# Twelve attention items in one list, and a joined state-space stage, in a four-layer tower on one core

### Which function is being tuned?

```python
# layer 2, first half: state-space layer, recurrence over the batch of one position
zg = einsum('tbd,ed->tbe', x, W_in) + b_in;  z, g = split(zg)
ga = sigmoid(g) * A;  bz = B * z
curr = ga * prev + bz                      # scan
h = h + layernorm(x + curr @ W_out + b_out, gamma, beta)      # x is layernorm(h)
# layer 2, second half
x = layernorm(h)
pooled = x.mean(axis=1)
route = softmax(gelu(pooled @ w1.T + b1) @ w2.T + b2)
idx_s, idx_t = argmax(route[:, :4]), argmax(route[:, 4:])      # one expert per sequence, for each kind
spatial  = attention(ln(x, norm_s) , weights of expert idx_s)              # 8 heads of 16
temporal = ln(x, norm_t) + causal_attention(ln(x, norm_t), weights of expert idx_t)
x = x + cross_attention(q from spatial, k and v from temporal)
```

### Which lines change?

The state-space layer, its norms, the pool and the router become one stage, state_space; its work is given chunk by chunk, without loops and without meetings inside. There is no third norm any more: l2_norm_again normalised the already normalised x, and its scale is now computed from the variance that the pool's norm has. With var' = var/(var+eps), it takes (var' + eps)^-0.5 times (var+eps)^-0.5 as ((1+eps) var + eps_twice)^-0.5, by one Ln and one Exp per chunk. Adding b_out and beta goes to GpSimd. The norms of this stage give TensorE no filler matmuls (stay_warm) any more. Spatial, temporal and cross attention become one stage, routed, over a list of twelve items. GRU_U goes from 16 to 32.

```diff
-GRU_U = 16
+GRU_U = 32
...
-        gsig, scanned, with_in = [ar.take(CH), ar.take(CH)], ar.take(TOK), ar.take(TOK)
+        gsig, scanned, with_in = [ar.take(CH) for _ in range(NCH)], ar.take(TOK), ar.take(TOK)
+        h_beta = ar.take(TOK)
...
+        def state_tensor(pe):
...
+            l2_norm.mean(pe, 0)
+            l2_norm.mean(pe, 1)
+            l2_norm.mean(pe, 2)
+            l2_norm.variance(pe, 0)
+            l2_norm.mean(pe, 3)
+            l2_norm.variance(pe, 1)
+            l2_norm.variance(pe, 2)
+            inputs(0)
+            l2_norm.variance(pe, 3)
+            for c in range(1, NCH):
+                inputs(c)
+            for c in range(NCH):
+                mm(pe, f"out{c}", f"y{c}", [f"scanned{c}"], [(W("l2_out"), part(scanned, c))])
+                if c:
+                    l2_out.mean(pe, c - 1)
...
+            for c in range(NCH):
+                pool_norm.mean(pe, c)
+                if c:
+                    variance(c - 1)
+            variance(NCH - 1)
+            route_tensor(pe)
...
+        def state_vector(v):
...
+            for c in range(NCH):
+                l2_norm.apply(v, c)
+            for c in range(NCH):
+                bz_of(c)
+                if c:
+                    ga_of(c - 1)
+            ga_of(NCH - 1)
...
+            v.tensor_tensor_scan(hscan, ga, bz, 0.0, ALU.mult, ALU.add).then_inc(*did("scan"))
...
+            out(0)
+            out(1)
+            l2_out.centre(v, 0)
...
+            add(0)
+            add(1)
+            pool_norm.centre(v, 0)
+            add(2)
+            pool_norm.centre(v, 1)
+            add(3)
+            pool_norm.centre(v, 2)
+            pool_norm.apply(v, 0)
+            pool_norm.centre(v, 3)
+            pooled(0)
+            for c in range(1, NCH):
+                pool_norm.apply(v, c)
+                pooled(c)
...
+            again(0)
+            again(1)
+            route_vector(v)
+            again(2)
+            again(3)
...
+        def state_scalar(a):
...
+            def twice(c):
+                a.wait_ge(*last())
+                a.activation(part(xa, c), bank("scalar", f"pn.var{c}"), ACT.Ln, scale=1.0 + EPS, bias=C("eps_twice")).then_inc(*did(f"pn.twice{c}"))
+                a.wait_ge(*last())
+                a.activation(part(xa, c), part(xa, c), ACT.Exp, scale=-0.5, bias=C("zero")).then_inc(*did(f"pn.outer{c}"))
...
+            for c in range(NCH):
+                twice(c)
+            route_scalar(a)
+
+        def state_gpsimd(g):
+            for c in range(NCH):
+                g.wait_ge(*after(f"ln.n{c}"))
+                g.tensor_scalar(part(with_in, c), part(ln2, c), W("l2_b_out"), None, ALU.add).then_inc(*did(f"x{c}"))
+            for c in range(NCH):
+                g.tensor_scalar(part(h_beta, c), part(h, c), W("l2_beta"), None, ALU.add).then_inc(*did(f"h_beta{c}"))
...
+        ITEMS = [(in_space, 0), (in_time, 0), (in_space, 1), (in_time, 1), (None, 0), (in_space, 2), (in_time, 2), (None, 1),
+                 (in_space, 3), (in_time, 3), (None, 2), (None, 3)]
+        NI = len(ITEMS)
...
+        def routed_tensor(pe):
...
+            inputs(0)
+            ps = fill(pe, "a0.v", "a0.vt")
+            for e in range(E2):
+                value(0, ps, e)
+            scores(0)
+            inputs(1)
+            for i in range(NI):
+                if i + 1 < NI - 1:
+                    scores(i + 1)
+                turn_tensor(pe, f"a{i}", soft[i % 2].s)
+                if i + 1 < NI - 1:
+                    ps = fill(pe, f"a{i + 1}.v", f"a{i + 1}.vt")
+                for e in range(E2):
+                    if i + 1 < NI - 1:
+                        value(i + 1, ps, e)
+                    heads(i, e)
+                if i + 2 < NI - 1:
+                    inputs(i + 2)
+                project(i)
+                if i == NI - 3:
+                    inputs(NI - 1)
+                    ps = fill(pe, f"a{NI - 1}.v", f"a{NI - 1}.vt")
+                    value(NI - 1, ps, 0)
+                    scores(NI - 1)
...
+        def routed_vector(v):
...
+            for i in range(NI):
+                probs_vector(v, f"a{i}", soft[i % 2])
+                if i:
+                    store(i - 1)
+                if i + 1 < NI:
+                    scores(i + 1)
+                if i + 2 < NI:
+                    inputs(i + 2)
+                outputs(i)
+                if i + 1 < NI:
+                    values(i + 1)
+                if i + 2 < NI:
+                    query(i + 2)
+            store(NI - 1)
```

More of the change, by code:

```diff
@@ L291 @@
 STAGES = ["select", "l0_norm", "l0_attention", "gru_norm", "gru_input", "gru_start", "gru", "gru_output", "l1_norm",
-          "l1_attention", "experts", "l2_norm", "l2_input", "l2_scan", "l2_output",
-          "pool", "route", "l2_norm_again", "l2_spatial", "l2_temporal", "l2_cross", "tail"]
+          "l1_attention", "experts", "state_space",
+          "routed", "tail"]
 ENGINES = ("tensor", "vector", "scalar", "gpsimd")
@@ L476, in norm @@
             return tensor, vector, norm_scalar
[L478 to L501, removed]
         class Norm:
@@ L1945, in l2_input_vector @@
[L1945 to L2009, removed]
+        def pos_major(ap, c):
+            return ap.rearrange("p (t b) -> p b t", b=B)[:, c * CB:(c + 1) * CB, :]
         r_h, r_sel = keep.take(B), keep.take(8)
@@ new lines, in tower @@
+        in_time = Part(1, lambda e: W(f"tq_{e}"), lambda e: W(f"tk_{e}"), lambda e: W(f"tv_{e}"),
+                       W("tk_b"), lambda e: W(f"tp_{e}"), W("norm_t_w"), W("norm_t_b"), lambda hh: C("causal"))
+        ITEMS = [(in_space, 0), (in_time, 0), (in_space, 1), (in_time, 1), (None, 0), (in_space, 2), (in_time, 2), (None, 1),
+                 (in_space, 3), (in_time, 3), (None, 2), (None, 3)]
+        NI = len(ITEMS)
+        turn_of = [sum(p is not None for p, _ in ITEMS[:i]) for i in range(NI)]
@@ new lines, in tower, with inputs, project, scores @@
+        item_x = lambda i: masked_x[turn_of[i] % 3]
+        item_in = lambda i: att_in[turn_of[i] % 4]
+        item_of = {(p.n, c): i for i, (p, c) in enumerate(ITEMS) if p is not None}
+        def routed_tensor(pe):
+            def inputs(i):
+                part_, c = ITEMS[i]
+                if part_ is None:
+                    mm(pe, f"a{i}.q", f"a{i}.q_read", [f"stored{item_of[0, c]}"], [(W("cr_in", 0, D), part(spatial, c))])
+                    mm(pe, f"a{i}.k", f"a{i}.kx3", [f"stored{item_of[1, c]}"], [(W("cr_in", D, 2 * D), part(temporal, c))])
+                    return
+                for key, w, b, reader in (("q", part_.wq, None, "q_read"), ("k", part_.wk, part_.k_bias, "kx3")):
+                    ps = fill(pe, f"a{i}.{key}", f"a{i}.{reader}")
+                    if b is not None:
+                        pe.matmul(ps.rearrange("p (b t) -> p b t", t=T), b, part_.chosen(c), start=True, stop=False)
+                    for e in range(E2):
+                        pe.wait_ge(*after(f"ex{i}.{e}"))
+                        ins = pe.matmul(ps, w(e), part(item_x(i), e), start=b is None and e == 0, stop=e == E2 - 1)
+                    ins.then_inc(*did(f"a{i}.{key}"))
+            def project(i):
+                part_, c = ITEMS[i]
+                if part_ is None:
+                    mm(pe, f"y{i}", f"stored{i}", [f"a{i}.o_read"], [(W("cr_out"), heads_out[i % 2])])
+                    return
+                ps = fill(pe, f"y{i}", f"stored{i}")
+                for e in range(E2):
+                    pe.wait_ge(*after(f"exo{i}.{e}"))
+                    ins = pe.matmul(ps, part_.wo(e), part(item_x(i), e), start=e == 0, stop=e == E2 - 1)
+                ins.then_inc(*did(f"y{i}"))
+            def scores(i):
+                scores_tensor(pe, f"a{i}", pair[i % 2], ITEMS[i][0] is in_time)
+            def value(i, ps, e):
+                part_, c = ITEMS[i]
+                if part_ is None:
+                    if e == 0:
+                        pe.matmul(ps, W("cr_in", 2 * D, 3 * D), part(temporal, c), start=True, stop=True).then_inc(*did(f"a{i}.v"))
+                    return
+                ins = pe.matmul(ps, part_.wv(e), part(item_x(i), e), start=e == 0, stop=e == E2 - 1)
+                if e == E2 - 1:
+                    ins.then_inc(*did(f"a{i}.v"))
+            def heads(i, e):
+                heads_tensor(pe, f"a{i}", pair[i % 2], e * CB // 4, (e + 1) * CB // 4)
+            inputs(0)
[10 more added lines that the diff above has]
+                    ps = fill(pe, f"a{i + 1}.v", f"a{i + 1}.vt")
+                for e in range(E2):
+                    if i + 1 < NI - 1:
[9 more added lines that the diff above has]
+                    scores(NI - 1)
@@ new lines, in routed_vector, with inputs, query, outputs @@
+        def routed_vector(v):
+            def inputs(i):
+                part_, c = ITEMS[i]
+                if part_ is None:
+                    return
+                r = turn_of[i]
+                if r >= 3:
```

(66 more changed lines are left out.)

455 lines of the change are left out of this document (160 added, 295 removed).

### Where does the old version spend its time?

The page is one execution under the profiler, slowest core; times in us unless marked ns, Lnnn a source line. Parts: engine busy times, 40 slices in busy tenths (PEclk is TensorE's granted clock), DMA queues, the critical chain, the costliest instruction groups (busy, mean ns, idle before and its releaser), DMA issues.

```text
span 1278.4 us, 34959 instructions
## 1 busy us (share of the span) xinstructions
PE 984.5 (77%) x15196; PEld 578.8 (45%) x15196; DVE 669.6 (52%) x1156; ACT 498.2 (39%) x758; POOL 164.3 (13%) x125
## 2 busy tenths in 40 slices
PE   0198898848787767887799996557897897779777
PEld 0044454433565624554578973114344443333444
DVE  7234543635454536885742224564575585553754
ACT  0163542414322245884634532324211221644734
POOL 6500000000000001221261243000010010100210
PEclk9999999969998987998799997767998998899889
DMA  8140000000000000001524620000000000000001
GB/s 349 49 191 3 3 3 4 3 3 1 2 5 5 4 0 2 3 4 33 204 89 128 209 79 25 31 0 1 1 2 2 1 2 1 2 2 1 2 2 34
DMA packets 24710, 47.37 MB, mean 37 GB/s; under 512 B 2288, under 2 KB 19056, under 8 KB 22896
## 3 DMA queue, kind: packets, MB, share of 16 engines
q1 hardware_dynamic: 19776, 30.94, 6.7%
q0 software_dynamic: 4784, 14.20, 3.5%
HBM read 37.53 MB, written 7.60 MB: 35 GB/s over the span
## 4 chain that ended last, share of the span: by engine, by line
PE 57%; DVE 20%; ACT 12%; issue 6%; POOL 3%; DMA 1%; DVEq 0%; SPq 0%; ACTq 0%; POOLq 0%
PE psum L580 12%; PE psum L898 6%; PE psum L2128 4%; PE psum L1262 4%; PE psum L1575 3%; PE psum L1584 3%; PE psum L790 2%; PE psum L832 2%; PE psum L422 2%; PE psum L2135 2%; PE psum L987 2%; PE psum L737 2%; PE psum L1548 2%; POOL arena L1904 2%; PE psum L2155 2%
## 5 line engine op out<-in xcount | busy, mean ns | idle before, releaser
L774 POOL TENSOR_TENSOR att<-att,cs 128x1024 f32<-128x1024 f32 x14 | 26.5, 1894 | 773.3 <-DVE att L767 766.3
L580 PE MATMUL psum<-xa,wt 128*128 128x512 f32 (+1 forms) x208 | 107.0, 651 | 9.8 <-SPq L377 4.2
L898 PE MATMUL psum<-xa,wt 128*128 128x512 f32 x192 | 98.6, 628 | 8.5 <-DVE arena L1043 7.0
L1262 PE MATMUL psum<-att,wt 128*32 128x64 f32 x3072 | 58.3, 226 | 17.5 <-DVE att L1290 9.3
L580 PEld LDWEIGHTS psum<-xa,wt 128*128 128x128 f32 x208 | 40.0, 207 | 52.9 <-issue 37.9
L2128 PE MATMUL psum<-arena,wt 128*128 128x512 f32 x128 | 58.4, 599 | 5.4 <-DVE arena L2171 5.4
L1262 PEld LDWEIGHTS psum<-att,wt 128*32 128x32 f32 x3072 | 47.8, 113 | 28.9 <-DVE att L1290 14.5
L1283 ACT ACTIVATE att<-psum 128x128 f32<-128x128 f32 x96 | 26.6, 278 | 80.4 <-PE psum L1262 77.2
L1139 ACT ACTIVATE arena<-psum,cs 128x512 f32<-128x512 f32 x64 | 44.0, 687 | 30.2 <-PE psum L898 25.7
L580 PE MATMUL psum<-ln,wt 128*128 128x512 f32 (+1 forms) x80 | 43.3, 694 | 9.4 <-SPq L377 5.6
L673 PE MATMUL psum<-cs,arena 128*128 128x128 f32 x16 | 4.4, 432 | 58.1 <-DMA arena<-in_x,arena 58.1
(11 more groups left out here) (371 smaller groups left out, 2114.8 us busy)
## 6 DMA issues: line engine op xcount, KB each, us to landing
arena<-in_x SPq DMA_DIRECT2D x8, 1024.0 KB, 7.4
wt<-in_w SPq DMA_DIRECT2D x3, 2048.0 KB, 11.6
wt<-in_w SPq DMA_DIRECT2D x1, 3592.0 KB, 19.2
slots_in<-arena SPq DMA_DIRECT2D x1, 2432.0 KB, 10.3
slots_out<-arena SPq DMA_DIRECT2D x19, 128.0 KB, 1.9
arena<-slots_in SPq DMA_DIRECT2D x15, 128.0 KB, 4.3
wt<-in_w SPq DMA_DIRECT2D x1, 1792.0 KB, 9.6
out<-arena SPq DMA_DIRECT2D x4, 256.0 KB, 2.3
```

Of the source, the lines that this page charges most:

```text
L580: ins = pe.matmul(ps[0:m, 0:rhs.shape[-1]] if len(rhs.shape) == 2 else ps[0:m, :].rearrange("p (a b) -> p a b", b=rhs.shape[-1]), lhs, rhs ...
L774: g.tensor_tensor(at.vz.rearrange("p (n x d) -> p n x d", x=2, d=16), at.vt.rearrange("p (n d) -> p n d", d=16).unsqueeze(2).to_broadcast( ...
L898: pe.matmul(ps, W(name, f * P, (f + 1) * P), part(xa, c), start=True, stop=True).then_inc(*did(f"{name}{c}.{f}"))
L1262: ins = pe.matmul(banks[g, u][j:j + 32, m * B:(m + 1) * B], W(w, k * 256 + m * P + j, k * 256 + m * P + j + 32), src[:, k * B:(k + 1) * B] ...
```

### How fast was the old version?

| | before |
|---|---|
| median of three runs | 1275.5 us |
| the profiled execution, its own time | 1280.18 us |
| its span in the profile | 1278.4 us |
| TensorE busy | 984.5 us (77%) |
| VectorE busy | 669.6 us (52%) |
| ScalarE busy | 498.2 us (39%) |
| GpSimd busy | 164.3 us (13%) |
| mean granted TensorE clock | 0.907 |
| chain that ended last: TensorE, VectorE, ScalarE | 57%, 20%, 12% |

### Faster or slower?

The kernel now needs 2.9% less time.

The changed kernel takes 1237.38 us (median of four runs, 1234.78 to 1238.71), beside 1276.08 us for the kernel before (1268.55 to 1277.02). The ratio is 0.9707, with a 95% interval of 0.9666 to 0.9748: faster by 3%.

The account below looks back on a forecast made before the run. TensorE was taken to bound full spatial and temporal stages; chains of VectorE, ScalarE and small matmuls, cut by meetings, the part ahead. Savings 19 + 10 + 11 + 10 + 2 - 2, about 50 us, gave 1225 us, range 1204 to 1246.

Parts of the forecast that it names:

- Joining the input loop: State-space input loop: joined to the norm, its 18.20 us should become 8, saving 10.
- Output norm and pool norm: State-space layer, from the input loop to the pool's reduce: the chain overlaps both norms, about 11 us saved.
- The third norm: From the pool's reduce to the first attention item, 27 us: the norm's 13.00 go, 9 to 10 saved net.
- the extra Ln and Exp: Ahead of the first attention item: these ScalarE operations delay Gelu by 4 us.
- The low clock at the list's start: Start of the attention list: TensorE enters at the low clock without filler, 2 us lost.
- The list: Layer 2 attention as one list of twelve items: 236.7 us becomes 218, 19 saved.
- eight routed items: Spatial and temporal items of the attention list: they cost TensorE 156 us, at 19.5 us a chunk.
- 36 us of idle time: Attention list, beyond TensorE's products: 7 us of filling, 20 of draining and 9 of waits at cross items.
- the price of a cross item: Attention list: each of four cross items costs TensorE 6 to 7 us, 26 in all.
- this wait: Attention list: cross items leave TensorE too little cover, waiting for ScalarE's keys or VectorE's masks, 9 us.
- The GRU in one pass: GRU: one meeting fewer saves 1 to 2 us, a guess.
- The strongest way to slower: Attention list: cross items drop the clock to about 0.65, 182 us become 270, kernel near 1295; slower by over 1%: 0.03.

### Why was the prediction right or wrong?

**What was measured, and its main cause.** The change takes the kernel from 1276.1 to 1237.4 us; the prediction said 1225, with a range of 1204 to 1246, so the direction and the range held and the gain was 39 us where 51 had been forecast. The main cause is the joined state-space stage, which includes the dropped third norm. From the end of the experts to the first attention item the traces have 110.1 us before and 84.0 us after, and with the three separate attention stages put back 26.5 of the 39 us stayed (1250.5 us). These 26.5 hold the GRU's part too, 6.4 us in its place and 2.1 in the time of the kernel with its two passes back, so 20 to 24 us are left for the state-space stage. No run undid the joining by itself. The rest of the gain is the attention list, 13.1 us by the same run and 14.2 by its trace. VectorE's work in the state-space stretch fell by 7.6 us and the stretch by 26.1; TensorE is busy 196.6 us in the attention stages before and 195.3 in the list. So mostly idle time of engines that wait for each other went.

**Joining the input loop, forecast 10 us: right, 9.0.** VectorE had 7.54 us of work in 18.20 us; once chunk follows chunk without meetings it has 8.47 in 9.40. The forecast for that part was 8 us. Its products with A take 1.00 and 1.08 us beside a working GpSimd, where they took 0.66 before.

**Output norm and pool norm, forecast about 11 us: mis-sized, 7.2.** The overlap of adding and pooling is there: from the first scaled output to the pool's last reduce 25.1 us became 16.8. The part before it did not shrink at all. From the end of the scan to the last centred chunk it took 11.0 us before and takes 12.1 now. TensorE comes to it from 12.24 us of idling (10.05 before) and its first four products take 3.75 us, where two take 1.02 a little later, so the clock is low. It gives its products and means in turn, and VectorE waits for each: 3.07, 1.02 and 1.02 us. The interleaved order shortened nothing here, because both engines wait for each other's last result. This is read from the trace; no run took it apart.

**The third norm, forecast 9 to 10 us: right in its place, not seen in the total.** The stretch from the pool's reduce to the first item went from 27.0 to 17.1 us, although the extra Ln and Exp delay the Gelu: TensorE waits 5.25 us for it, and 0.50 us where they are taken out, so 4.7 us where 4 had been forecast. With the third norm put back the stretch was 26.4 us, but the kernel only 2.2 us slower, less than these runs can tell from none. The attention list behind it took 224.3 us instead of 231.5. Of these 7.2 us, 2.4 are the higher clock that the norm and its fillers leave to the list. The other 4.8 lie at the end of the list, where TensorE has two waits of 2.44 and 1.95 us in the changed kernel that the profile puts down to no engine. With the third norm back they are missing, but so they are with only the GRU in two passes again. So most of what the norm seemed to give back was not its doing.

**The low clock at the list's start, forecast 2 us lost: right.** The granted clock is 0.50 from 845.2 to 862.2 us, the 1.2 GHz level, after single small products with waits of 2 to 5 us between them. The first softmax sum comes 20.8 us after the first item, where it took 18.5 us before and takes 18.5 us with the third norm and its fillers back: 2.3 us. The router lost time to the low clock too, which the prediction had not counted: 17 filler matmuls in its gaps, with the clock at 1.00 up to the first item, shorten its two groups of small products from 6.42 to 3.47 us, yet delay its logits by 2.9. That kernel took 1230.8 us, 6.5 less. Its list was 4.4 us ahead at the last item but one and 9.3 at the end; the difference is again the two waits that it does not have. This case's runs show the clock falling when TensorE idles and staying high with fillers. The Trainium skill, "TensorE: Matmul & The Clock Gate", section "HAM oscillation — how this bites in real kernels", describes such swings between the two levels in kernels that wait between groups of matmuls; by that rule, the trace agrees.

**The list, forecast 236.7 to 218 us and 19 us saved: the term that was mis-sized.** It took 231.5 us. The sum had 182 us of TensorE's products (156 for eight routed items, 26 for four cross items) and 36 us of idle time (7 of filling, 9 of waits, 20 of draining). Measured were 195.3 us busy and 36.3 us idle. So the step that failed is the price of a cross item, 6 to 7 us: the four keep TensorE busy for 35.9 us in the list and kept it busy for 33.9 us in the 45.8 us of their own stage. Part of that is the clock, 0.91 over the list; in the kernel with fillers in the router, where it is 0.95, they take 30.8 us (190.1 less 159.3), still over 26. The prediction had read 19.70 us of work in a window of 27 us, which is not three items but 2.4, if they are spread evenly over their stage (an estimate from these numbers). The routed items came out near their forecast: a list of these eight alone has 159.3 us of products and takes 173.4 us, against 190.9 us in two stages.

The idle time is right as a sum, partly by luck, since its parts are not. Between 943 and 1062 us of the changed kernel TensorE waits for the copy of a routed item's keys (2.4 us, twice), for masks (3.7 and 2.1) and for the scaled softmax (2.6 and 1.3), 14.5 us in all where 9 were forecast, because the short products of a cross item no longer cover what VectorE and ScalarE owe for the item after it. The prediction named exactly this wait. And 4.4 us are the two waits that the profile puts down to no engine, which were not forecast. Taken off the list the four cross items save 59.9 us, more than the 45.8 us that they took in a stage of their own. Placed behind the others they cost 49.9 us, and the kernel takes 1227.3 us: the mixed order is worse than no mixing by 10 us.

**The GRU in one pass, forecast 1 to 2 us as a guess: the total held, the reasoning did not.** The boundary between two passes had cost 7 us, not the price of a meeting: 10.24 us between two steps that elsewhere lie 3.2 apart. With 16 steps a pass put back, the GRU took 6.4 us more, the kernel only 2.1. The list with the same instructions was 5.6 us shorter in that trace (225.9 us), 4.8 of it where the changed kernel has its two waits of 2.44 and 1.95 us. Only code ahead of the list differs between these two kernels; why it moves such waits stays open. So the 2.1 us are near the guess by luck.

**How the terms add up.** In the two traces 9.0 + 7.2 + 9.9 us lie in the stretch before the attention, 5.1 in the attention and 6.4 in the GRU, 37.6 together. Another 7.9 us lie where the change does nothing, 5.5 of them behind the last sum. The profiled executions are 45.5 us apart and the medians 38.7, so single terms are good to a few us. The strongest way to slower, a clock of 0.65 over the whole list, did not come: it was 0.91, the same as in the three stages before. Its 1295 us also do not follow from the prediction's terms: 270 us in place of 182 add 88 us to 1225, which is 1313.

### What carries over to other kernels?

Joining stages paid here where meetings cut a chain of small results: 18.20 us with 7.54 us of VectorE work became 9.40. It gave nothing where the chain alternates between two engines. Take the work of one item from its whole stage, not from a window inside it. Before mixing a short item among long ones, compare its TensorE work with what the other engines must finish before the next item can start; in this kernel the short ones were better kept together at the end, by 10 us. A stage that is taken out may have kept TensorE's clock up for the next one (2.4 us here), so measure the stage behind it as well. And when a small edit moves time in a distant stage, look for waits there that no engine explains: about 5 us of the list came and went with code that stands ahead of it.

### What did the runs show of the hardware that was not expected?

**The jump back of the GRU's loop holds TensorE for 4 us.** In the kernel before, TensorE is let go at 388.94 us, has nothing that the profile shows to wait for, and starts the next pass at 392.86. Chain of waits of the kernel before, start, length, what:

```profile
388.94 3.92 issue
392.86 1.65 PE psum L1255 x6
394.50 2.82 PE psum L1262 x96
```

With two passes put back, the same row has 5.80 us of idle time "issue". The products after it run at the low clock (1.65 us where six take 0.94), which makes 7 us with the meeting. The short input loop of the same kernel, whose pass has 8 matmuls where the GRU's has 16 steps of 102, restarts in 0.61 us:

```profile
808.91 0.61 issue
809.52 6.67 PE psum L580 x8
```

The Trainium skill, "Runtime: NRT & Kernel Launch", section "Instruction fetch mechanics", says that a taken branch out of the loaded window makes the engine wait for its code. That fits the long pass and the short one; no run here separates the fetch from the rest of the restart.

**Waits without a releaser stand in straight code too.** Rows of 128 matmuls of 32 columns and their weight loads are broken by gaps of 1.4 to 2.7 us with no releaser: at 1077.97 us (2.44) and 1089.58 (1.95) in the changed kernel, at 1098.74 (2.73) and 1106.84 (1.57) with three stages, at 1031.93 (2.18), 1071.43 (1.57) and 1083.04 (1.94) with the list in the order of the stages, at 956.56 (2.45) with the GRU in two passes, and none of 0.8 us or more in the list without cross items, in the one behind the third norm or in the one behind the router with fillers. Between the changed kernel and the one with the GRU in two passes the list's code is the same, and only what stands ahead of it in the program differs. At the end of the list, where nothing covers them, they cost their full length: 32.0 us from the last sum but one with both gaps, 27.1 to 27.2 us in the three kernels with the same list and no gap there. The same section of that page calls the cost of crossing a block of code mostly hidden. Whether these gaps are such crossings was not tried; if they are, they are not hidden here.

**GpSimd slows VectorE.** The same product of 128x512 with A, in the timeline of VectorE before, and after beside GpSimd's additions, which run until 800.87 us:

```profile
806.98 0.66 DVE L1956 TENSOR_SCALAR arena<-arena,vec 128x512 f32 x1 [0.21 <-DVE arena L1952]
807.87 0.66 DVE L1956 TENSOR_SCALAR arena<-arena,vec 128x512 f32 x1 [0.22 <-DVE arena L1956]
```
```profile
795.44 1.00 DVE L2042 TENSOR_SCALAR arena<-arena,vec 128x512 f32<-128x512 f32 x1
...
797.78 1.08 DVE L2042 TENSOR_SCALAR arena<-arena,vec 128x512 f32<-128x512 f32 x1
...
800.23 1.86 DVE L2042 TENSOR_SCALAR arena<-arena,vec 128x512 f32<-128x512 f32 x2
```

0.66 us became 1.00 and 1.08 while GpSimd worked. The Trainium skill, "GPSIMD Engine Reference", section "1. Specifications", has the two engines share their interfaces to SBUF, and names VectorE instructions in a two-port mode or with two inputs in SBUF as those that contend. The trace agrees on the contention. Its product has one tensor input and one scalar per partition; in which mode it ran the trace does not tell. The read of PSUM into the same buffer kept its time, 1.13 to 1.16 us before and 1.14 after.
